# Pass two of cross attention: six steps' last tiles, the diagonal and the final multiply on GpSimd, four probability slots

### What is the reference?

```python
q1 = split_heads(x1 @ Wq1, N1)
k = jnp.concatenate([k1, k2], axis=1)
v = jnp.concatenate([v1, v2], axis=1)
sim = jnp.einsum('bihd,bjhd->bhij', q1.astype(jnp.float32), k.astype(jnp.float32)) * scale
attn = jax.nn.softmax(sim, axis=-1)
out = jnp.einsum('bhij,bjhd->bihd', attn, v)
out = out.reshape(B, N1, h * d)
return out @ Wo + bo
...
x = x + _L0_xattn_ref(_layernorm(x, axis=-1), ctx_1024, L0_xattn_Wq1, L0_xattn_Wk1, L0_xattn_Wv1, L0_xattn_Wk2, L0_xattn_Wv2, L0_xattn_Wo, L0_xattn_bo)
```

### Which lines change?

In the steps whose chunk number is divisible by 3 (0, 3, ..., 15), GpSimd sums both tiles of the second pair, and VectorE neither; such a pair's bank is free after VectorE's subtraction. In the other steps the split stays at three tiles and one. den_last gets two tiles, and a head's total is one add of two tiles and one of one. The diagonal goes to GpSimd, behind its adds of step 15. ScalarE copies the spread reciprocals from PSUM to SBUF (den_spread) in step 16, and GpSimd multiplies by them in step 0 of the head after. For the last head both stay on VectorE. The probability rings have four slots in place of three (the high one lies in the memory of probs_hi_lo), the score banks stay three, and the hardware loop has two rounds of six steps. ScalarE waits once, ahead of pass two, for the stores of the keys. ScalarE and VectorE now wait for GpSimd's den_last only before the second pair of a step.

```diff
+PROBS = 4
+UNROLL = 6
+LOOPED = 2
...
-            PHR = sb(first, "p_hi_ring", [P, 3, 2, N], F32R)
-            PLR = sb(first, "p_lo_ring", [P, 3, 2, N], F32R)
+            PLR = sb(first, "p_lo_ring", [P, PROBS, 2, N], F32R)
             DA = sb(first, "den_pairs", [P, 2, 2, N])
-            DP = sb(first, "den_last", [P, 2, N])
+            DP = sb(first, "den_last", [P, 2, 2, N])
+            BC = sb(first, "den_spread", [P, N])
...
+        PHR = PHL[:, 0:PROBS * 2 * N].rearrange("p (k y n) -> p k y n", k=PROBS, y=2)
...
+        def shared(c):
+
+            return c % 3 == 0
+
+        def sums_before(c):
+
+            return 2 * c - (c + 2) // 3
...
+            def bank(self, j):
+                return (2 * self.r + j) % 3
+
+            def slot(self, j):
+                return (2 * self.r + j) % PROBS
...
+                first = first_chunks(h)
+                for c in range(first):
+                    step(Step(h, c))
                 with eng.Fori(0, LOOPED) as i:
-                    for u in range(BODY):
-                        step(h, i * BODY + first_chunks(h) + u, i * BODY + g0 + u, (g0 + u) % BODY)
-                for c in range(first_chunks(h) + LOOPED * BODY, CHUNKS):
-                    step(h, c, pass_of(h, c), pass_of(h, c) % BODY)
-
...
+            def cross_scores(s, j):
+
+                if not s.among_first(1) and not (s.among_first(2) and j == 0):
+                    if j:
+                        pe.wait_ge(s_free, s.back(1).sums(0))
+                    elif shared(s.back(2).c):
+                        pe.wait_ge(pl_done, s.back(2).pair(1 + 1))
+                    else:
+                        pe.wait_ge(s_free, s.back(2).sums(1))
...
-            def step(h, c, g, r):
-                turn = g // BODY if isinstance(g, int) else None
-                before = (h, c - 1) if c else (h - 1, CHUNKS - 1)
+            def step(s):
                 for j in range(2):
-                    cross_scores(h, g, j, r, turn)
-                    if c or h:
-                        if c == 1 and j == 0 and h >= 2:
-                            pe.wait_ge(o_paired, h - 1)
-                        hb, cb = before
-                        gb = g - 1
-                        cross_values(hb, cb, gb, j, (r - 1) % BODY, gb // BODY)
-
...
-                    cross_scores(h, g, j, r, (g0 + u) // BODY + i)
-                    cross_values(h, None, g - 1, j, (r - 1) % BODY, (g0 + u - 1) // BODY + i)
+                    cross_scores(s, j)
+                    if s.is_chunk(0) and s.h == 0:
+                        continue
+                    if s.is_chunk(1) and j == 0 and s.h >= 2:
+                        pe.wait_ge(bc_kept, s.h - 1)
+                    cross_values(s.back(1), j)
+                if s.h and s.is_chunk(14):
+                    den_columns(s.h - 1)
+                if s.h and s.is_chunk(16):
+                    den_spread(s.h - 1)
...
-            def step(h, c, g, r):
+            for p in range(PAIRS):
+                act.wait_ge(k_out[p], (CHUNKS + 1) * 64)
+
+            def cross_probs(s, j):
+
+                k = s.slot(j)
+                bank = SP[s.bank(j)]
+                act.wait_ge(s_ready, s.pair(j + 1))
+                if not s.among_first(2):
+                    act.wait_ge(pv_pair, s.pair(j - 3))
+                    if j:
+                        act.wait_ge(den_last, s.number(-1))
+                nc.scalar.activation(PHR[:, k, :, :], bank[:], ACT.Exp, scale=SCALE_A).then_inc(e_hi, 1)
+                nc.scalar.activation(bank[:], bank[:], ACT.Exp, scale=SCALE_A).then_inc(e_done, 1)
+
+            def keep_spread(h):
+
+                act.wait_ge(fin_ready, h + 1)
+                if h:
+                    act.wait_ge(o_paired, h)
+                copy(BC[rows_of(h), :], OB2[rows_of(h), h % 2, :]).then_inc(bc_kept, 1)
+
+            def step(s):
                 for j in range(2):
-                    cross_probs(g, j, r)
-                if h and is_chunk(c, 1):
-                    low_half(h - 1)
+                    cross_probs(s, j)
+                if s.h and s.is_chunk(1):
+                    low_half(s.h - 1)
+                if s.h and s.is_chunk(16):
+                    keep_spread(s.h - 1)
...
+            def cross_lo(s, j):
+
+                k = s.slot(j)
+                bank = SP[s.bank(j)]
+                dve.wait_ge(e_done, s.pair(j + 1))
+                if not s.among_first(2):
+                    dve.wait_ge(pv_pair, s.pair(j - 3))
+                    if j:
+                        dve.wait_ge(den_last, s.number(-1))
+                tt(PLR[:, k, :, :], bank[:], PHR[:, k, :, :], ALU.subtract).then_inc(pl_done, 1)
+                acc = DA[:, s.h % 2]
+                if j and shared(s.c):
                     return
-                dve.wait_ge(s_free, pi)
+                if s.is_chunk(0):
+                    if s.h >= 2:
+                        dve.wait_ge(den_sum, s.h - 1)
+                    nc.vector.tensor_copy(acc, bank[:]).then_inc(s_free, 1)
+                    return
+                dve.wait_ge(s_free, s.sums(j - 1))
                 if j == 0:
-                    tt(acc, acc, SP[k][:], ALU.add).then_inc(s_free, 1)
+                    tt(acc, acc, bank[:], ALU.add).then_inc(s_free, 1)
                 else:
-                    tt(acc[:, 0, :], acc[:, 0, :], SP[k][:, 0, :], ALU.add).then_inc(s_free, 1)
-
-            def rows_of(h):
-                return slice(h % 2 * DH, (h % 2 + 1) * DH)
+                    tt(acc[:, 0, :], acc[:, 0, :], bank[:, 0, :], ALU.add).then_inc(s_free, 1)
 
...
@@ -1341,9 +1383,10 @@
 
                 dve.wait_ge(fin_den, h + 1)
                 nc.vector.reciprocal(RL[:, h, :], OB2[:, h % 2, 0:QT]).then_inc(fin_inv, 1)
+                if h < H - 1:
+                    return
                 dve.wait_ge(fin_inv, h + 1)
-                if h:
-                    dve.wait_ge(fin_ready, h)
+                dve.wait_ge(fin_ready, h)
                 diagonal(RC, RL[:, h, :]).then_inc(fin_diag, 1)
 
             def normalise_cross(h):
@@ -1351,16 +1394,14 @@
                 dve.wait_ge(fin_ready, h + 1)
                 tt(OU[rows_of(h), h // 2, :], OU[rows_of(h), h // 2, :], OB2[rows_of(h), h % 2, :], ALU.mult).then_inc(o_paired, 1)
...
-            def step(h, c, g, r):
+            def step(s):
                 for j in range(2):
-                    cross_lo(h, c, g, j, r)
-                if h:
-                    if is_chunk(c, 1):
-                        take_out(h - 1)
-                    if is_chunk(c, 14):
-                        invert_cross(h - 1)
-                    if is_chunk(c, 16):
-                        normalise_cross(h - 1)
+                    cross_lo(s, j)
+                if s.h:
+                    if s.is_chunk(1):
+                        take_out(s.h - 1)
+                    if s.is_chunk(14):
+                        invert_cross(s.h - 1)
 
             over_head(dve, step)
             take_out(H - 1)
@@ -1404,7 +1445,7 @@
                 dve.wait_ge(b_den, 2 * p + 2)
                 if p >= 2:
                     dve.wait_ge(b_out, 2 * (p - 2) + half + 1)
-                nc.vector.reciprocal(DA[:, p % 2, 0, cols], DP[:, p % 2, cols]).then_inc(b_inv, 1)
+                nc.vector.reciprocal(DA[:, p % 2, 0, cols], DP[:, p % 2, 0, cols]).then_inc(b_inv, 1)
 
             latent_queries_lo(0)
             latent_queries_lo(1)
@@ -1605,40 +1646,59 @@
             for k in range(KT):
                 ctx_lo(1, k, (CCHUNKS - 1) * KT + k + 1)
 
-            def step(h, c, g, r):
-
-                k = pair_slot(g, 1, r)
-                acc = DP[:, h % 2, :]
-                pool.wait_ge(e_hi, 2 * g + 2)
-                if is_chunk(c, 0):
-                    if h >= 2:
-                        pool.wait_ge(den_sum, h - 1)
-                    pool.wait_ge(pl_done, 2 * g + 2)
-                    gt(acc, PHR[:, k, 1, :], PLR[:, k, 1, :], ALU.add).then_inc(den_last, 1)
+            def step(s):
+
+                k = s.slot(1)
+                tiles = slice(0, 2) if shared(s.c) else slice(1, 2)
+                acc, hi, lo = DP[:, s.h % 2, tiles, :], PHR[:, k, tiles, :], PLR[:, k, tiles, :]
+                pool.wait_ge(e_hi, s.pair(2))
+                if s.is_chunk(0):
+                    if s.h >= 2:
+                        pool.wait_ge(den_sum, s.h - 1)
+                    pool.wait_ge(pl_done, s.pair(2))
+                    gt(acc, hi, lo, ALU.add).then_inc(den_last, 1)
+                    if s.h >= 2:
+                        pool.wait_ge(den_last, s.number(1))
+                        normalise(s.h - 2)
                     return
-                if h and is_chunk(c, 1):
-                    den_total(h - 1)
-                pool.wait_ge(den_last, g)
-                gt(acc, acc, PHR[:, k, 1, :], ALU.add).then_inc(den_half, 1)
-                pool.wait_ge(den_half, half_count(h, g))
-                pool.wait_ge(pl_done, 2 * g + 2)
```

(166 more changed lines are left out.)

2 lines of the change are left out of this document (removed).

### Where does the old version spend its time?

How to read it: one execution, slowest core, us unless ns; L and a number is a source line. 1 busy time by engine, 2 the same in 40 slices (tenths; PEclk the granted TensorE clock), 3 DMA queues, 4 the chain that set the end, 5 groups by cost and what they waited for, 6 DMA issues and landing times.

```text
span 1779.9 us, 24291 instructions
## 1 busy us (share of the span) xinstructions
PE 1691.4 (95%) x6966; PEld 1165.7 (65%) x6966; DVE 1284.3 (72%) x1432; ACT 917.3 (52%) x1134; POOL 618.7 (35%) x495
## 2 busy tenths in 40 slices
PE   6999999999998979999999999997999999999998
PEld 3666666666654657677677676664656768658686
DVE  4687877777776969999999999826757631287312
ACT  4222222222213969999999999715534533256332
POOL 3111111111100646666666666500142214441242
PEclk8999999999998989999999999999998999998999
DMA  5676767676655565545555554300032032120031
GB/s 189 153 176 174 177 175 177 173 177 173 160 136 148 165 245 163 160 151 162 159 157 156 160 164 149 93 3 1 1 138 72 1 124 90 56 71 1 18 107 41
DMA packets 161642, 222.23 MB, mean 125 GB/s; under 512 B 14448, under 2 KB 84464, under 8 KB 160432
## 3 DMA queue, kind: packets, MB, share of 16 engines
q1 hardware_dynamic: 161584, 221.47, 42.9%
HBM read 144.74 MB, written 72.35 MB: 122 GB/s over the span
## 4 chain that ended last, share of the span: by engine, by line
PE 84%; DVE 9%; issue 4%; ACT 2%; DMA 1%; DVEq 0%; SPq 0%; ACTq 0%
PE banks L522 21%; PE banks L590 8%; PE banks L948 7%; PE banks L578 7%; PE banks L591 6%; PE banks L579 6%; PE banks L543 5%; PE banks L932 3%; PE banks L794 3%; PE banks L664 3%; PE banks L813 2%; DVE cross_max L1295 1%; DVE p_lo_ring L1319 1%; PE banks L488 1%; PE banks L481 1%
## 5 line engine op out<-in xcount | busy, mean ns | idle before, releaser
L1295 DVE TENSOR_REDUCE cross_max<-banks 128x1024 f32 (+1 forms) x272 | 318.8, 1220 | 103.3 <-PE banks L543 103.3
L1319 DVE TENSOR_TENSOR p_lo_ring<-banks,p_hi_ring 128x1024 fp32r<-128x1024 f32 x272 | 330.7, 1216 | 19.4 <-ACT banks L1036 18.6
L1035 ACT ACTIVATE p_hi_ring<-banks 128x1024 fp32r<-128x1024 f32 x272 | 279.2, 1027 | 55.6 <-PE banks L579 52.3
L1036 ACT ACTIVATE banks<-banks 128x1024 f32<-128x1024 f32 x272 | 277.9, 1022 | 0.0
L578 PE MATMUL banks<-q_hi_twice,k_ring 128*128 128x512 f32 x544 | 230.2, 423 | 13.1 <-DMA k_one_ring<-k_kept 11.5
L590 PE MATMUL banks<-p_hi_ring,v_ring 128*128 128x512 f32 x544 | 230.8, 424 | 6.0 <-DVE p_lo_ring L1319 6.0
L1625 POOL TENSOR_TENSOR den_last<-den_last,p_lo_ring 128x512 f32<-128x512 f32 x128 | 166.0, 1297 | 155.7 <-DVE p_lo_ring L1319 155.2
L579 PE MATMUL banks<-q_lo_shift,k_one_ring 65*128 65x512 f32 x544 | 219.0, 403 | 0.0
L591 PE MATMUL banks<-p_lo_ring,v_ring 128*128 128x512 f32 x544 | 215.4, 396 | 0.0
L1597 POOL TENSOR_TENSOR ctx_lo<-probs,ctx_hi 128x512 fp32r<-128x512 f32 x64 | 82.3, 1289 | 381.0 <-ACT ctx_hi L969 381.0
L1622 POOL TENSOR_TENSOR den_last<-den_last,p_hi_ring 128x512 f32<-128x512 f32 x128 | 165.5, 1293 | 22.6 <-ACT p_hi_ring L1035 6.7
(11 more groups left out here) (240 smaller groups left out, 2963.5 us busy)
## 6 DMA issues: line engine op xcount, KB each, us to landing
k_kept<-probs_hi_lo SPq DMA_DIRECT2D x272, 128.0 KB, 2.3
v_kept<-out_acc SPq DMA_DIRECT2D x68, 512.0 KB, 3.4
k_ring<-k_kept SPq DMA_DIRECT2D x136, 256.0 KB, 3.0
v_ring<-v_kept SPq DMA_DIRECT2D x136, 256.0 KB, 2.7
k_one_ring<-k_kept SPq DMA_DIRECT2D x136, 128.0 KB, 3.3
ffn_ring<-wffn SPq DMA_DIRECT2D x22, 768.0 KB, 4.5
probs<-ctx_t SPq DMA_DIRECT2D x64, 256.0 KB, 4.3
w_qkv_then_out<-wqkv SPq DMA_DIRECT2D x2, 3072.0 KB, 10.0
```

The lines of the kernel that those rows point to most:

```text
L1035: nc.scalar.activation(PHR[:, k, :, :], SP[k][:], ACT.Exp, scale=SCALE_A).then_inc(e_hi, 1)
L1036: nc.scalar.activation(SP[k][:], SP[k][:], ACT.Exp, scale=SCALE_A).then_inc(e_done, 1)
L1295: nc.vector.tensor_reduce(CMX[:, 2 * p:2 * p + 2, qt, at].rearrange("p h c -> p (h c)"), SP[j % 3][:], AX_X, ALU.max).then_inc(ap_used, 1)
L1319: tt(PLR[:, k, :, :], SP[k][:], PHR[:, k, :, :], ALU.subtract).then_inc(pl_done, 1)
```

### How fast was the old version?

| | |
|---|---|
| median of 3 runs | 1789.4 us (1778.88 to 1791.85) |
| the profiled execution's own time | 1782.47 us |
| its span in the trace | 1779.9 us |
| busy over the span | PE 1691.4 us, DVE 1284.3, ACT 917.3, POOL 618.7 |
| busy from 900 to 1000 us (inside pass two) | PE 99.04 us, DVE 99.87, ACT 93.11, POOL 63.82 |
| pass two, first to last p_lo_ring write | 569.5 to 1146.0 us |

### What was predicted before the run?

VectorE was taken to set pass two's pace: 70.8 us a head less moved work gives about 65.5, plus 4.5 of stalls makes 70; eight heads give 6 us, up to 10 with the first head. Forecast 1780 us, between 1764 and 1800.

### Did it help?

The edit cost 1.2% of the run time.

| | before | changed |
|---|---|---|
| median | 1785.16 us (1778.88 to 1791.85, 4 runs) | 1807.93 us (1799.73 to 1811.03, 4 runs) |
| changed over before | | 1.012, 95% interval 1.0063 to 1.0177 |
| profiled execution | 1782.47 us, span 1779.9 | 1799.73 us, span 1797.8 |
| first to last subtraction of pass two | 569.5 to 1146.0, 576.5 us | 574.2 to 1160.8, 586.5 us |

The kernel became slower by 1.2%. Of the 17.9 us between the two spans, 10.0 lie between the first and the last subtraction of pass two, 4.7 ahead of it and 3.2 behind it.

What follows compares the result with a forecast made beforehand.

Steps and rivals of the forecast that it cites:

- Both stalls: Pass two, GpSimd's late work in steps 3 and 15: 1.5 us and 3 us lost, 4.5 us a head.
- the spread's wait for the diagonal: Step 15's diagonal stands behind two GpSimd adds of 2.39 us, so TensorE waits at the spread: 3 us lost.
- the exponential of step 3: Step 3's second pair, due at 11.4 us, waits for GpSimd's adds of step one, ending at about 13 us: 1.5 us lost.
- the term of the saving: Pass two: work taken off VectorE shortens a head from 70.8 us to about 65.4 us, before stalls.
- six short sums: Six of 17 steps in pass two: short sum off VectorE, 0.59 us each, 3.5 us a head saved.
- 1.2 for the diagonal: Pass two: taking the diagonal off VectorE saves 1.2 us a head.
- 0.7 for the multiply: Pass two: taking the last multiply off VectorE saves 0.7 us a head.
- 63.2 us a head: TensorE's floor in pass two, 17 x 3.72 us, plus the sums over columns; nobody goes much under 65.5 us.
- The way named as the strongest to slower: Pass two: both stalls in full, unshared steps staying at 4 us; a head 72 us, the kernel 1799 us.
- The four slots, their new place and the longer loop: Rival set in an experiment: these cost the time, steps above 4.1 us, kernel 10 us or more slower; no chance given.
- GpSimd's higher load: Rival set in experiments: GpSimd's load slows pass two; step 16 over 6 us, kernel within 5 us of 1808; no chance given.

### Why was the prediction wrong?

The main cause of the slowdown is the place of the diagonal in GpSimd's order. In step 15 it stands behind two double adds of 2.4 us, so TensorE, in order, waits 2.3 us at the spread of step 16, and with it the scores behind it. With the diagonal moved ahead of these adds and nothing else changed, a head fell from 73.16 to 70.11 us and the kernel's ratio to before from 1.012 to 0.9992. That is 3.05 us a head; the medians, 1807.93 and 1786.06 us, are 22 us apart, and pass two alone, from first to last subtraction, fell from 586.5 to 568.5 us.

Point by point:

- **Both stalls were foreseen, and their sum at its size.** Forecast was 3 us for the spread's wait for the diagonal and 1.5 us for the exponential of step 3, which waits for GpSimd's adds; 4.5 us a head. Measured were 3.05 us (a head with the diagonal behind the adds less one with it ahead of them) and 1.42 us (70.86 with the multiply on GpSimd, 69.44 with it back on VectorE, diagonal on VectorE in both). That the first came out so close is in part luck: TensorE's wait itself was 2.3 us, and in every other head the granted clock fell to 1.2 GHz for 3.4 us behind it, which no term foresaw. Two heads with such a drop lost 3.3 and 3.5 us by the order, three without one 2.6 to 3.0 us; where in a head the rest of it went was not traced further.
- **The step that failed is the term of the saving: 5.3 us a head was forecast, about 2.1 was real** (70.80 before plus 4.5 of stalls less 73.16 after). The forecast took VectorE's removed work for saved time: 3.5 us for six short sums of 0.59 us, 1.2 for the diagonal, 0.7 for the multiply. With 3.2 us a head less saved, a head came to 73.2 us where 70 was forecast, and the kernel to 1807.93 us where 1780, between 1764 and 1800, was forecast.
  - The six sums gave 1.3 us a head in place of 3.5: with sharing (and the order of the total that goes with it) as the only difference between two kernels, a head took 69.44 against 70.73 us. A shared step shrank from 3.99 to 3.68 us and not to 3.40, as VectorE then waits for ScalarE's exponentials and these for TensorE's scores, and step 7 takes 4.16 us in place of 4.0. The forecast held only TensorE against VectorE's saving (63.2 us a head), and no sum for ScalarE: its four exponentials start 0.92 us apart, 3.68 us a step. With one tile of exponentials left out shared steps took VectorE's own 3.40 us, with all sixteen matmuls; with one matmul left out and all exponentials they took 3.55 to 3.63.
  - The diagonal gave 0.75 us in place of 1.2: step 14 went from 5.40 to 4.61 us.
  - The multiply gave nothing: with the diagonal on VectorE, steps 15 and 16 together take 8.54 us with the multiply on VectorE and 8.54 us with it on GpSimd. VectorE waits there in any case for the exponential behind the spread: 1.07 us without the multiply, 0.35 us with it (head 4).
- **Two costs at the ends of pass two were left out of the sum.** The last add of the last head's total starts 3.5 us later behind the last subtraction, and ScalarE's table load costs 1 us at the start of the pass.
- **The way named as the strongest to slower was the one that came**: both stalls in full and a head of 72 us. It is 73.2 us. It was priced at 1799 us, but slower by over 1% was given a chance of 0.11, and the range ended at 1800 us.
- **Rivals.** The four slots, their new place and the longer loop are cleared: with them alone a head takes 70.73 us against 70.80. GpSimd's higher load didn't slow VectorE's main work: its subtraction takes 1.220 us on average against 1.216 before, with GpSimd busy for 85 in place of 64 of 100 us.

What is not explained: of the 4.7 us by which pass two started later, 2.7 lie within the first 20 us of the kernel (16.7 against 19.4 us for the first layer norm's diagonal). Kernels with the diagonal and the multiply on VectorE showed both values (16.9 us with sharing, and 19.6 us where only the ring and the loop are new), so neither move is needed for it; the two traced kernels with the diagonal on GpSimd showed 19.4 and 19.5 us. The cause stays open.

### What carries over to other kernels?

When work moves to an idle engine, its share of busy time says whether it fits, and its order says whether it is on time: put the small result that another in-order engine waits for ahead of the long work in the same step. A saving on the busiest engine counts only down to where the next engine in the chain gets in its way, so hold it against every engine of the chain (here ScalarE, 3.68 us against 3.40), step by step and not only in the sum over a loop; that step 15 took 3.40 us with nothing left out suggests that a lead won in a long step is carried into the next, and it was not tested further. And a stall found in such a tally is a change to make: the same instructions in another order took the 1.2% back.

### What did the runs show of the hardware?

A VectorE instruction with both inputs in SBUF was slowed by GpSimd, one with an input in PSUM was not. Tile recip of the kernel with only the diagonal back on VectorE: eight of the crossed kind (min/median/max ns), and five of the same shape in the layer norms.

```profile
L1279 DVE TENSOR_TENSOR recip<-ident,den_inverse x8: 692/1260/1267, 713.4 to 1155.0; 128x512 f32<-128x512 f32 x8
L1279 DVE TENSOR_TENSOR recip<-ident,norm_cols x5: 691/691/908, 16.5 to 1677.8; 128x512 f32<-128x512 f32 x5
```

The diagonal takes 1.26 us while GpSimd adds, and 0.69 us for the last head, when GpSimd is idle. In head 4 it ran from 925.99 to 927.25 us, while an add of GpSimd ran from 925.41 to 926.70. The Trainium skill, "SBUF — State Buffer", section "SBUF: two separate sides", says that VectorE with two SBUF inputs and a GpSimd instruction that reads SBUF share a pair of ports under an exclusive lock, so that one waits for the other. This trace agrees: 0.57 us more for two SBUF inputs, with the end 0.55 us behind that of the add, and 1.220 against 1.216 us for the subtraction, which reads a bank.

GpSimd took 1.29 us for a sum of 128x512 where VectorE took 0.68 us with one input in PSUM. The Trainium skill, "GPSIMD Engine Reference", section "Engine selection", calls it about two times slower for instructions of two inputs; here it is 1.9 times. A sum of 128x1024 took 2.4 us, and the diagonal, whose inputs are both broadcast, 1.04 us.

TensorE's granted clock in the later layers differed between traces of kernels that are alike there: 0.86 from 1346 to 1396 us in the kernel before, 0.69 from 1336 to 1386 us in the one with both parts back on VectorE. These are means over stretches that were partly at 1.2 and partly at 2.4 GHz. From the last subtraction of pass two to the end the former took 633.9 us and the latter 647.9 us, more than pass two had gained. What sets it off was not tested, nor why in the changed kernel the same idle time of 2.3 us was followed by a drop in one head and by none in the next.
